# Four of eight key tiles of the second half's probabilities turned by VectorE and DRAM transfers instead of TensorE; scales packed by head

## The edit

In the second half of each head, the key tiles 0 to 3 of the four query tiles are no longer transposed by TensorE. The scores of rows 4 to 7 are written with the first 512 keys permuted (the keys are read in the order p, b, j, k), so that VectorE can transpose the probabilities in squares of 32 x 32 in place; a transfer writes the four rows of squares to DRAM, and four transfers per head read them back with the partitions rearranged. ScalarE then copies the moved tile into moved_high and GpSimd subtracts it for moved_low, each of two slots. TensorE multiplies the tiles of a second half in the order 0, 4, 5, 1, 6, 2, 7, 3. All eight rows of scores of a head are now made during the second half of the head before. The scales of Q and K are copied once into a packed array in DRAM (per head, then per group), and scales and integers are loaded by separate calls; the integers and one rotary term have one buffer instead of two, PT_low two instead of three, and the weights of q2 and q3 share places with q0 and k and are prepared in their own unit.

```diff
-WEIGHTS = ["k", "q0", "va", "vb", "q1", "q2", "q3", "o0", "o1", "o2", "o3"]
-INPUTS = ["k", "q0", "va", "vb", "q1", "q2", "q3"]
-PREPARED = ["o0", "o1", "q0", "k", "va", "vb", "q1", "o2", "o3", "q2", "q3"]
-PREPARED_FIRST = ["q0", "k", "q1", "o0", "o1", "o2", "o3", "q2", "q3"]
+WEIGHT_SPAN = 112.0
+SLOT = {"k": 0, "q0": 1, "va": 2, "vb": 3, "q1": 4, "q2": 1, "q3": 0, "o0": 5, "o1": 6, "o2": 7, "o3": 8}
+SLOTS = 9
...
+INPUTS = ["k", "q0", "va", "vb", "q1"]
+OWN = ("q2", "q3", "o0", "o1", "o2", "o3")
+PREPARED = ["q2", "q3", "o0", "o1", "q0", "o2", "k", "va", "vb", "q1", "o3"]
...
-FIRST = "T F V O S S S T S T T V O V V"
-FIRST_P = "F P P T S O T T V S T V S P V S O P V"
-EARLY = "S T T F V S T V S S T O O V V"
-THIRD = "T S F T V S T S S T V V O O V"
-LATE = "S T T T S F V T V T V O V T T V T S S O V T V V V"
-LAST = "T F T T V F V T V T V S T O V S T V S T V S V O V F V"
-LAST_P = "T F T T V F V P T V P T V P S T O V P S T V S T V S V O V F V"
+FIRST = "F T T O F V T V T O O V V O"
+FIRST_P = "F O T F O O T P T V P V P P T O V V"
+EARLY = "F O T T F T V T V O O V V O"
+THIRD = "F T F O F T O T V T O V F O V V"
+LATE = "T S T S T S S V V S V T V S S V S V V V"
+LAST = "T S T V T V V S S T V V S S S S V S V V"
+LAST_P = "T S T S V S V T P S P V S V V T V S S V P P V S"
+VALUES = ([0, 1, 2, 3], [0, 4, 5, 1, 6, 2, 7, 3])
+MOVED = 4
...
-            if c == 0:
-                scores = [("scores", u, h, i) for i in range(4, 8)]
-            elif h + 1 < REP:
-                scores = [("scores", u, h + 1, i) for i in range(4)]
-            else:
-                scores = [] if last else [("scores", u + 1, 0, i) for i in range(4)]
+            scores = []
+            if c:
+                head = (u, h + 1) if h + 1 < REP else (u + 1, 0)
+                scores = [("scores", *head, i) for i in range(NT)] if head[0] < UNITS else []
...
-            of = {"T": [("turn", u, h, c, j) for j in range(n)], "V": [("values", u, h, c, j) for j in range(n)],
+                values = [("rows_v", u + 1, t) for t in VALUES[1][:4]]
+            of = {"T": [("turn", u, h, c, j) for j in range(4 * c, n)], "V": [("values", u, h, c, j) for j in VALUES[c]],
...
+        rope_a, rope_b = rope[:, 0:2, :], rope[:, 2, :]
+        raw = sb("raw", [P, HID], i32)
...
+        packed_q = nc.dram_tensor("packed_q", (NKV * REP, KT, P), f32, kind="Internal").ap()
+        packed_k = nc.dram_tensor("packed_k", (NKV, KT, P), f32, kind="Internal").ap()
+        squares = [nc.dram_tensor(f"squares{n}", (4, P, HALF), f32, kind="Internal").ap() for n in range(2)]
...
-            return (i + 1) * P // (2 if i >= 4 else 1)
+            return min(i + 1, MOVED) * P
...
+            def load_scales(u, w):
+                n = weight_number[u, w]
+                _, _, dst, src = weight_tiles(u, w)
+                if n >= 2:
+                    if seen.new(w_done, n - 1):
+                        sp.wait_ge(w_done, n - 1)
+                if w[0] in "kq":
+                    if seen.new(packed, 32):
+                        sp.wait_ge(packed, 32)
                 sp.dma_start(dst, src).then_inc(w_loaded[n % 2], 16)
-                sp.dma_start(sdst, scales).then_inc(w_loaded[n % 2], 16)
+            def load_raw(u, w):
+                n = weight_number[u, w]
+                dst, src, _, _ = weight_tiles(u, w)
+                if n:
+                    if seen.new(scaled, n):
+                        sp.wait_ge(scaled, n)
+                sp.dma_start(dst, src).then_inc(w_loaded[n % 2], 16)
...
+            def move_out(u, h, i):
+                n = head_of(u, h)
+                if seen.new(squared, 4 * n + i - 3):
+                    sp.wait_ge(squared, 4 * n + i - 3)
+                if n > 1:
+                    if seen.new(moved_in[n % 2], 64 * (n // 2)):
+                        sp.wait_ge(moved_in[n % 2], 64 * (n // 2))
+                sp.dma_start(squares[n % 2][i - 4].rearrange("p (b n) -> p b n", b=4),
+                             row_squares(i).rearrange("p (b n) -> p b n", b=4)).then_inc(moved_out[i - 4], 16)
+            def move_in(u, h):
+                n = head_of(u, h)
+                for i in range(4):
+                    if seen.new(moved_out[i], 16 * (n + 1)):
+                        sp.wait_ge(moved_out[i], 16 * (n + 1))
+                if n:
+                    if seen.new(moved_done, 4 * n):
+                        sp.wait_ge(moved_done, 4 * n)
+                back = squares[n % 2].rearrange("r (a k) (b n) -> b k (r a) n", a=4, b=4)
+                for b in range(4):
+                    sp.dma_start(moved[32 * b:32 * (b + 1), :, :, :].rearrange("p t j q -> p t (j q)"),
+                                 back[b]).then_inc(moved_in[n % 2], 16)
...
+            for dst, src in ((packed_q, scales_q), (packed_k, scales_k)):
+                sp.dma_start(dst, src.rearrange("k (h n) -> h k n", n=P)).then_inc(packed, 16)
...
+            def moved_tile_low(u, h, j):
+                need = 4 * head_of(u, h) + j + 1
+                assert next(moved_order) == need
+                if seen.new(moved_high_done, need):
+                    pool.wait_ge(moved_high_done, need)
+                high, low = (ap[:, j % 2, :].rearrange("p (t q) -> p t q", t=16) for ap in (moved_high, moved_low))
+                nc.gpsimd.tensor_tensor(out=low, in0=moved[:, :, j, :], in1=high.bitcast(f32),
+                                        op=ALU.subtract).then_inc(moved_done, 1)
...
+            def moved_tile_high(u, h, j):
+                k = head_of(u, h)
+                assert next(moved_order) == 4 * k + j
+                if seen.new(moved_in[k % 2], 64 * (k // 2 + 1)):
+                    act.wait_ge(moved_in[k % 2], 64 * (k // 2 + 1))
+                if k or j >= 2:
+                    reader = ("values", *divmod(k if j >= 2 else k - 1, REP), 1, (j + 2) % 4)
+                    if reader in valued_number:
+                        if seen.new(valued, valued_number[reader]):
+                            act.wait_ge(valued, valued_number[reader])
+                    else:
+                        need = head_number[reader[1:4]]
+                        if seen.new(o_full, need):
+                            act.wait_ge(o_full, need)
+                copy(moved_high[:, j % 2, :].rearrange("p (t q) -> p t q", t=16),
+                     moved[:, :, j, :]).then_inc(moved_high_done, 1)
...
+            def turn_squares(u, h, i):
+                need = score_number[u, h, i]
+                if seen.new(exp_done, need):
+                    dve.wait_ge(exp_done, need)
+                nc.vector.transpose(row_squares(i), row_squares(i)).then_inc(squared, 1)
...
-                        mm = nc.tensor.matmul(ps[:, lo:hi], lhs[:, tile], keys[:, lo:hi], start=first, stop=last)
+                        moving = keys[:, lo:hi]
+                        if i >= 4 and lo == 0:
+                            moving = moving.rearrange("p (j b k) -> p b j k", j=MOVED, b=4)
+                        mm = nc.tensor.matmul(ps[:, lo:hi], lhs[:, tile], moving, start=first, stop=last)
...
-                has_turned("turn", u, h, c, j)
+                step = ("values", u, h, c, j)
+                if j >= 4 * c:
+                    has_turned("turn", u, h, c, j)
+                elif seen.new(moved_done, 4 * head_of(u, h) + j + 1):
+                    pe.wait_ge(moved_done, 4 * head_of(u, h) + j + 1)
                 if seen.new(v_low, value_number[u - u % 2, j]):
                     pe.wait_ge(v_low, value_number[u - u % 2, j])
-                if j == 0:
+                first, last = j == VALUES[c][0], j == VALUES[c][-1]
+                if first:
                     n = head_number[u, h, c]
                     if n > 1:
                         if seen.new(ctx_made, n - 1):
                             pe.wait_ge(ctx_made, n - 1)
-                last = j == 4 * c + 3
                 at = slice(max(0, j - 4 * c) * P, HALF)
-                mm = product(O_ps[:, at], [(both(V_high, V_low, slice(None), u % 2, j),
-                                            both(PT_high, PT_low, slice(None), j % TURNS, at))],
-                             start=j == 0, stop=last)
-                if last:
-                    mm.then_inc(o_full, 1)
+                if j < 4 * c:
+                    turned_tile = moved_high[:, j % 2, :], moved_low[:, j % 2, :]
+                else:
+                    slot = slot_number[step]
+                    turned_tile = PT_high[:, slot % TURNS, at], PT_low[:, slot % LOWS, at]
+                mm = product(O_ps[:, at], [(both(V_high, V_low, slice(None), u % 2, j), turned_tile)],
+                             start=first, stop=last)
+                mm.then_inc(o_full if last else valued, 1)
...
```

More of the change, by code:

```diff
@@ new lines @@
+LATE = "T S T S T S S V V S V T V S S V S V V V"
[3 more added lines that the diff above has]
+MOVED = 4
+def parts(u):
+    q = lambda v, h: [("project", v, f"q{h}", c) for c in range(2)]
```

(98 more changed lines are left out.)

149 lines of the change are left out of this document (82 added, 67 removed).

## The computation

```python
def _dequant_matmul(x, qw, scales):
    w = (qw.astype(jnp.float32) - ZERO) * jnp.repeat(scales, GS, axis=0)
    return x @ w
...
scores = jnp.einsum('bhqd,bhkd->bhqk', q, k) / math.sqrt(HD)
causal = jnp.tril(jnp.ones((s, s), dtype=bool))
scores = jnp.where(causal[None, None], scores, jnp.finfo(scores.dtype).min)
attn = jax.nn.softmax(scores.astype(jnp.float32), axis=-1).astype(q.dtype)
ctx = jnp.einsum('bhqk,bhkd->bhqd', attn, v)
ctx = ctx.transpose(0, 2, 1, 3).reshape(b, s, NH * HD)
return _dequant_matmul(ctx, qw_o, scales_o)
...
xn = _layernorm(x, axis=-1)
x = x + _L0_attn_ref(xn, ...) + _L0_ffn_ref(xn, ...)
```

## Baseline

| | |
|---|---|
| time, median of 3 runs | 2106.31 us (2105.9 to 2106.75) |
| the profiled execution's own time | 2108.06 us |
| its span in the trace | 2106.3 us |
| busy, TensorE (PE) | 2084.7 us (99%) |
| busy, TensorE's weight loads (PEld) | 1806.4 us (86%) |
| busy, VectorE (DVE) | 1510.7 us (72%) |
| busy, GpSimd (POOL) | 1213.4 us (58%) |
| busy, ScalarE (ACT) | 993.5 us (47%) |
| chain that ended last | PE 94%, DVE 3%, POOL 1%, ACT 1%, issue 1% |
| DMA packets, bytes | 160923, 145.88 MB |
| granted clock of TensorE, mean | 0.998 |

### Its profile

One profiled execution on the slowest core, in us unless ns is written; L12 is line 12 of the kernel. 1 busy time (PEld: TensorE's weight loads), 2 busy tenths in 40 slices (PEclk: granted clock), 3 DMA queues, 4 the chain that ended last, 5 costly groups with the idle time before them and its releaser, 6 DMA issues.

```text
span 2106.3 us, 31748 instructions
## 1 busy us (share of the span) xinstructions
PE 2084.7 (99%) x11690; PEld 1806.4 (86%) x11692; DVE 1510.7 (72%) x3056; ACT 993.5 (47%) x2199; POOL 1213.4 (58%) x1117
## 2 busy tenths in 40 slices
PE   8999999999999999999999999999999999999999
PEld 6888888888888888888888888888888888888887
DVE  6757776777767777677767777677776777767776
ACT  3145454554544545454444445454544545445453
POOL 3745665556655566456664666555665656646542
PEclk9999999999999999999999999999999999999999
DMA  6522222322312233232363422222231224313112
GB/s 222 156 41 61 58 69 56 61 56 56 81 46 57 59 61 76 44 67 58 61 149 80 114 59 63 49 71 61 56 78 34 71 46 79 73 31 70 36 41 66
DMA packets 160923, 145.88 MB, mean 69 GB/s; under 512 B 26368, under 2 KB 117248, under 8 KB 160256
## 3 DMA queue, kind: packets, MB, share of 16 engines
q1 hardware_dynamic: 157312, 137.80, 28.3%
q0 software_dynamic: 2112, 4.19, 0.6%
q10 hardware_dynamic: 1344, 1.85, 0.3%
HBM read 133.06 MB, written 10.75 MB: 68 GB/s over the span
## 4 chain that ended last, share of the span: by engine, by line
PE 94%; DVE 3%; POOL 1%; issue 1%; ACT 1%; DMA 0%; SPq 0%; DVEq 0%; POOLq 0%
PE ring L1123 43%; PE ring L1253 20%; PE O_ps L1123 19%; PE turned L1264 11%; POOL rope L683 1%; DVE rope L991 0%; POOL Q_low L691 0%; DVE rope L993 0%; DVE PT_low L924 0%; DVE stats L880 0%; DMA Y<-in_x 0%; DVE rope L992 0%; PE turned L1168 0%; ACT Q_high L736 0%; DVE xnT_low L924 0%
## 5 line engine op out<-in xcount | busy, mean ns | idle before, releaser
L736 ACT ACTIVATE PT_high<-turned 128x512 fp32r<-128x512 f32 (+3 forms) x771 | 359.2, 488 | 516.1 <-PE turned L1264 496.1
L790 ACT ACTIVATE probs<-probs,negmax 128x128 f32<-128x128 f32 (+7 forms) x512 | 398.1, 777 | 229.6 <-DVE negmax L1002 222.5
L924 DVE TENSOR_TENSOR PT_low<-turned,PT_high 128x512 fp32r<-128x512 f32 (+3 forms) x771 | 410.5, 555 | 117.0 <-ACT PT_high L736 108.6
L1002 DVE CUSTOM_DVE_ANT_0 probs<-ring,mask_row 128x128 f32<-128x128 f32 (+7 forms) x512 | 386.0, 754 | 83.1 <-PE ring L1253 74.2
L698 POOL TENSOR_TENSOR ctx_low<-ctx_f,ctx_high 128x512 fp32r<-128x512 f32 x128 | 165.4, 1292 | 410.0 <-ACT ctx_high L736 410.0
L1264 PE MATMUL turned<-ident,probs 128*128 128x128 f32 x2304 | 344.5, 273 | 0.0
L683 POOL TENSOR_TENSOR rope<-rope 128x512 f32<-128x512 f32 x160 | 206.9, 1293 | 177.0 <-DVE rope L993 175.9
L1264 PEld LDWEIGHTS turned<-ident,probs 128*128 128x128 f32 x2304 | 273.2, 140 | 35.5
L1123 PE MATMUL O_ps<-PT_high,V_high 128*128 128x512 f32 (+3 forms) x768 | 284.9, 371 | 7.1 <-DVE PT_low L924 7.1
L1043 DVE TENSOR_TENSOR Y<-ring,Y 128x512 f32<-128x512 f32 x256 | 177.0, 692 | 126.0 <-PE ring L1123 121.8
L1123 PE MATMUL O_ps<-PT_high,V_low 128*128 128x512 f32 (+3 forms) x768 | 265.9, 346 | 0.0
(11 more groups left out here) (115 smaller groups left out, 3861.1 us busy)
## 6 DMA issues: line engine op xcount, KB each, us to landing
R_sb<-row_sums SPq DMA_DIRECT2D x128, 256.0 KB, 4.1
raw<-in_qw_q SPq DMA_DIRECT2D x64, 256.0 KB, 4.8
scl<-in_scales_q SPq DMA_DIRECT2D x64, 256.0 KB, 8.6
raw<-in_qw_o SPq DMA_DIRECT2D x64, 256.0 KB, 4.5
scl<-in_scales_o SPq DMA_DIRECT2D x64, 256.0 KB, 4.8
raw<-in_qw_k SPq DMA_DIRECT2D x16, 256.0 KB, 4.5
scl<-in_scales_k SPq DMA_DIRECT2D x16, 256.0 KB, 6.1
raw<-in_qw_v SPq DMA_DIRECT2D x16, 256.0 KB, 4.4
```

Source lines behind the costliest of these rows:

```text
L736: return nc.scalar.activation(dst, src, ACT.Copy)
L790: nc.scalar.activation(probs[:, at], probs[:, at], ACT.Exp, bias=negmax[:, i:i + 1], scale=-1.0, accum_out=sums[:, i:i + 1]).then_inc(exp_ ...
L924: nc.vector.tensor_tensor(out=dst, in0=src, in1=high.bitcast(f32), op=ALU.subtract).then_inc(pt_low, 1)
L1002: nc.vector.tensor_tensor_reduce(probs[:, prob_at[i]:prob_at[i] + n], score_place(u, h, i), mask_row[:, TOKENS - n:TOKENS], -1.0, -MASKED, ...
```

## Measured

Run time went down by 3.1%.

The changed kernel takes 2041.74 us (median of 4 runs, 2040.05 to 2045.65) against 2106.5 us (2105.9 to 2106.75) of the kernel before: the ratio is 0.9693, with a 95% interval of 0.9681 to 0.9705. It is 3.1% faster, 36.7 us above the forecast of 2005 us and inside the range of 1985 to 2055.

The account below looks back on a forecast made before the run. TensorE was taken to bound the kernel: 118 us of turned tiles saved, less about 10 us for score rows, net 108 us, gave 1998 us; some 7 us of new short waits made 2005 us, range 1985 to 2055.

Parts of the forecast that it names:

- The step that named TensorE as the bound: Whole kernel: TensorE busy 2084.7 of 2106.3 us, 94% of the chain of waits, so work taken from it shortens the time.
- The transposes' worth: TensorE, second halves: each turned value tile costs 0.46 us; dropping four per head, 256 in all, saves 118 us.
- forecast net of 108: TensorE: 118 us saved on turned tiles, less about 10 us for the cut score row, giving 1998 us before new waits.
- The score rows: Row of five blocks cut into 512 and 128 columns: 0.34 against 0.29 us, three times per head, about 10 us.
- The permuted key reads: Other score rows on TensorE: they keep their cost if these reads stream at full rate, which no row shows.
- The waits: TensorE: some 7 us added for new short waits, taking 1998 us to 2005 us.
- 16 to 18 us of chain against about 20 us of other work: Each head, last scores to first moved value product: row maximum through subtraction, estimated to fit within other TensorE work.
- VectorE's exchange: VectorE: 256 subtractions of 0.56 us exchanged for 256 square transposes of similar size.
- The DMA share: DMA queue: roughly 260000 more packets at about 61 ns lift it to some 70%, less what the packed scales save.
- The path to a slower kernel: Transfers land late, GpSimd stalls in order, TensorE waits over 2 us per head: 2125 us; chance of slower 0.09.

## Afterwards

### Why the prediction held, and where it was off

**The cause of the gain.** The time fell from 2106.5 to 2041.7 us because 1024 transposes left TensorE, which was busy for 99% of the span. With 1024 transposes put back on it, and all else as changed, the kernel took 2121.6 us, 80 us more, and was slower than before. The step that named TensorE as the bound, on a chain of waits that was 94% its own, was right. The rest of the change costs 14 us on balance (2121.6 against 2107.3 us), so the gain is not from there. The packed scales alone left the time at 2106.6 us, a ratio of 0.9996 (0.9987 to 1.0006).

The Trainium skill, page "VectorE: DVE Perf Modes", section "The three transpose paths", says that VectorE's transpose turns squares of 32 x 32 separately and not a tile of 128 x 128. This kernel uses it so: the squares took 705 ns per 128 x 512 on VectorE, and transfers through DRAM make the rest of the turn. No run here tries a whole tile.

**The transposes' worth was put somewhat too high.** The forecast priced a turned tile at 0.46 us from the distance between two such tiles, 118 us for 256. That distance holds a stall of about 0.08 us of the first product behind the transposes (0.31 instead of 0.23 us to the next matmul). The stall mostly stayed, as other transposes still stand before a product or a score row: the value products took 441.9 us in all before and 441.5 us in the run without the transfers. Summed from start to start, the transposes themselves took 217.1 us before and 107.9 us after, 109 us for 1024, or 107 ns each. With the trip through DRAM left out, TensorE's busy time was 104.2 us below that of the kernel before, against a forecast net of 108.

**The score rows were put too dear.** The forecast took 10 us for cutting the row of five blocks into 512 and 128 columns. Its three products took 0.98 us against 0.93 us before (1017.28 to 1018.21 us in the kernel before), 3 us over 64 heads. The permuted key reads, which the forecast left open, run at full rate: the row of eight blocks took 1.39 us in both kernels.

**The waits were the step that missed.** The forecast allowed some 7 us for new waits. TensorE's idle time rose by 29.4 us, and more stood in its busy time, as matmuls at the lower clock and short waits hidden under overlap. Two causes are to be kept apart.

The first has nothing to do with the turned tiles. Without its transposes a second half begins its products earlier, and at 15 of them TensorE waits for VectorE to read O_ps out: 10.9 us, where the kernel before has none and the run with the transposes put back has none. This is what fills the forecast's 7 us. The run without the transfers, which made every other step (on old data), still has it; its idle time is 9.1 us above the kernel before, and it took 2010.2 us, 5 us from the forecast.

The second is the trip through DRAM, which the squares of 32 x 32 make between VectorE's transpose and TensorE's product. Leaving it out took 31.5 us off the changed kernel, so the trip is where most of the missing gain went. By the traces of the two:

- The ordinary heads, about 21 us, the largest part (12.0 and 9.3 us in single executions, which carry a few microseconds). The forecast set 16 to 18 us of chain against about 20 us of other work. The trace has 17.8 us from a head's last scores to its first moved tile (one turned by VectorE and transfers) against 18.9 us to its use, medians of 61 heads: a margin of 1 us, and TensorE's order is fixed. In 12 of the 61 heads the first moved tile was just in time or late, in 23 the last, which GpSimd subtracts in order behind other work.
- The head before the change of the batch, 6.1 us. Four loads of 1 MB run beside the squares, which are used 14.1 us after issue instead of 7.3 us. With those loads left out (later units then work on the first batch's rows) the kernel took 2036.6 us, 5 us less.
- The last head, 4.2 us. Its transfers were not late (6.8 us from issue to use), but nothing covers the chain: there are no next head's scores, and no projections follow. TensorE made its last scores at 1996.1 us, ran out of other work at 2007 us and waited 8.25 us. Without the transfers it still waited 4.33 us. The forecast reckoned one margin for all heads. With this head's tiles turned by TensorE as before, the kernel took 2031.6 us: 10.1 us less, more than the trip alone costs, since maximum, exp, square transposes, copy and subtraction have no cover there either.

The short waits of the ordinary heads yield to either end of the chain. With GpSimd's subtraction cut from 1.29 to 0.25 us, transfers unchanged, the kernel took 2022.6 us, 19.2 us less; no moved tile of an ordinary head was waited for, and the ordinary heads were 18 us shorter. The idea that these waits come from the transfers alone fell with that run. What share each link owns has no single answer, since removing either removes them, and longer heads do too: with the transposes put back they were gone.

**The side engines.** GpSimd was forecast at about 1540 us and was busy for 1527.3. VectorE's exchange was nearly even, as forecast: 165.3 us of subtractions for 179.7 us of square transposes. The DMA share was forecast at some 70% and came to 50%. The forecast's own 61 ns for each of 260,000 more packets gives 79% before what the packed scales save; the squares in fact took 172,000 packets (298,808 against 126,776 in the run without their transfers), and the packed scales saved 30,500. No run varies this average alone; what was in flight beside the squares at 1019 us cost about 5 us.

**The path to a slower kernel** needed a wait of more than 2 us per head. It was there in kind, squares that land late, but the trip cost 31.5 us over 64 heads, 0.49 us each.

The Trainium skill, page "Perfetto Trace Analysis", section "Identifying the Most-Contended Engine", calls matmul busy time a poor measure of how close TensorE is to its limit, because pipelined matmuls look smaller in the trace, and asks for the arithmetic done against the peak and for the share of weight loads. The traces agree in part: TensorE made the same 10668 matmuls with and without the transfers, and its busy time differs by 8.2 us. Yet the busy share of 99% before named the bound rightly.

### What to carry to other kernels

Work taken off the engine that sets the end is worth its distance in the timeline, less the waits that the shortened stretch lays bare: here 1024 transposes put back added 103 us of busy time and 80 us of time, since 24 us of waits went, 10.9 of them for a buffer being read out and 6.7 for moved tiles. So look for both kinds, the detour's own and those of every buffer whose reader used to be covered. Before sending data on a long detour, count the cover separately for the last round and for any round that shares the queues with large loads, and keep the short path there; the last head alone was worth 10 us. The average shares of DMA (50%) and of GpSimd (75%) did not show these waits; the order in which the pieces arrive did.

### What was not expected of the hardware

- TensorE's granted clock fell to its lower level (1.2 instead of 2.4 GHz) within the idle stretches of 6.1 and 8.25 us and was still there when work began again: matmuls of 512 columns lay 0.43 us apart instead of 0.23, and the window from 2015 to 2021 us has a granted clock of 0.50. With the last head turned by TensorE the wait and the slow stretch there left together (granted clock 1.00 from 2005 to 2029 us).
- Reading the moving operand in permuted runs of 32 elements cost nothing: 0.23 us per 512 columns, as in order.
- A transfer of squares from DRAM landed in 4.7 us by the median; a group of four was used 7.3 us after its first issue by the median, and one issued among 1 MB loads only after 14.1 us.
